# Mixture-of-experts block with gated attention: TensorE's filler products are taken out

**Profiler page.** The page is one execution under the profiler, slowest core; times in us unless marked ns, Lnnn a source line. Parts: engine busy times, 40 slices in busy tenths (PEclk is TensorE's granted clock), DMA queues, the critical chain, the costliest instruction groups (busy, mean ns, idle before and its releaser), DMA issues.

```text
span 76.0 us, 1238 instructions; the slowest of 8 cores (67.7 to 76.0 us)
## 1 busy us (share of the span) xinstructions
PE 71.1 (94%) x427; PEld 64.7 (85%) x427; DVE 44.4 (58%) x125; ACT 32.6 (43%) x60; POOL 29.3 (39%) x32
## 2 busy tenths in 40 slices
PE   4989999999999999999999999999999999999910
PEld 4978888997999999979899999999899899988700
DVE  0253899999938466484653398574754943660040
ACT  1502699489163706505089953454355033020020
POOL 5031236976949162361524093093623600000000
PEclk9999998888888888888888888888888888888885
DMA  0869999999998999999500000000000000000002
GB/s 6 147 137 288 304 296 281 310 316 312 217 52 216 354 340 322 294 280 338 208 12 0 0 0 0 0 4 9 0 0 0 0 0 0 0 0 0 0 0 69
DMA packets 5525, 9.71 MB, mean 128 GB/s; under 512 B 656, under 2 KB 2704, under 8 KB 5520
## 3 DMA queue, kind: packets, MB, share of 16 engines
q1 hardware_dynamic: 5232, 9.57, 44.1%
q10 hardware_dynamic: 288, 0.07, 0.4%
HBM read 9.51 MB, written 0.13 MB: 127 GB/s over the span
## 4 chain that ended last, share of the span: by engine, by line
PE 87%; DMA 3%; DVE 3%; POOL 1%; issue 1%; ACT 1%; DVEq 0%
PE psum L260 30%; PE psum L214 15%; PE psum L216 13%; PE psum L215 13%; PE psum L224 7%; DMA x_sb<-x 3%; PE psum L307 1%; POOL rstd L446 1%; PE psum L279 1%; PE psum L271 1%; PE psum L334 1%; PE psum L286 1%; DVE stats L471 1%; PE psum L321 1%; DVE yT L588 1%
## 5 line engine op out<-in xcount | busy, mean ns | idle before, releaser
L161 POOL TENSOR_TENSOR w_lo<-stage,w_hi 128x512 fp32r<-128x512 f32 x17 | 22.2, 1311 | 22.2 <-ACT w_hi L372 22.2
L260 PE MATMUL psum<-h,stage 128*128 128x256 f32 x88 | 26.2, 436 | 0.0
L214 PE MATMUL psum<-x,w_hi 128*128 128x256 f32 x76 | 26.2, 344 | 0.0
L483 DVE TENSOR_TENSOR h<-psum,route 128x512 f32<-128x512 f32 x19 | 13.1, 690 | 18.0 <-ACT psum L376 17.9
L216 PE MATMUL psum<-x,w_lo 128*128 128x256 f32 x76 | 23.1, 304 | 0.0
L215 PE MATMUL psum<-x,w_hi 128*128 128x256 f32 x76 | 23.1, 304 | 0.0
L376 ACT ACTIVATE psum<-psum 128x512 f32<-128x512 f32 x19 | 11.1, 582 | 22.4 <-PE psum L216 22.2
L260 PEld LDWEIGHTS psum<-h,stage 128*128 128x128 f32 x88 | 17.9, 222 | 2.1
L214 PEld LDWEIGHTS psum<-x,w_hi 128*128 128x128 f32 x76 | 16.7, 220 | 1.2 <-issue 0.7
L215 PEld LDWEIGHTS psum<-x,w_hi 128*128 128x128 f32 x76 | 16.8, 221 | 0.4
L216 PEld LDWEIGHTS psum<-x,w_lo 128*128 128x128 f32 x76 | 16.7, 220 | 0.0
(11 more groups left out here) (90 smaller groups left out, 43.5 us busy)
## 6 DMA issues: line engine op xcount, KB each, us to landing
stage<-w_all SPq DMA_DIRECT2D x14, 384.0 KB, 16.1
stage<-w_all SPq DMA_DIRECT2D x7, 256.0 KB, 6.7
stage<-w_all SPq DMA_DIRECT2D x2, 512.0 KB, 9.3
col_sb<-columns SPq DMA_DIRECT2D x1, 322.0 KB, 9.2
stage<-w_all SPq DMA_DIRECT2D x2, 128.0 KB, 4.4
x_sb<-x SPq DMA_DIRECT2D x1, 128.0 KB, 5.4
bqk_bc<-bias_row SPq DMA_DIRECT2D x1, 128.0 KB, 14.4
xT_sb<-xT SPq DMA_DIRECT2D x1, 128.0 KB, 16.0
```

The costliest lines, as they stand in the source:

```text
L161: eng.tensor_tensor(flat(w_lo, c % W_RING, 0, 2), flat(stage, c, 0, 2), flat(w_hi, c % W_RING, 0, 2).bitcast(F32), ALU.subtract).then_inc( ...
L214: nc.tensor.matmul(dst, hi, pair[:, 0, :], start=True, stop=False)
L260: last = nc.tensor.matmul(ffn_ps, stage[:, m, 2, b, :], h[:, m % H_RING, b * T:(b + 1) * T], start=(m == 0 and b == 0), stop=(m == PAIRS - ...
L483: nc.vector.tensor_tensor(h[:, n % H_RING, :].rearrange("p (b t) -> p b t", b=2), gate_ps[n % GATE_RING].rearrange("p (b t) -> p b t", b=2 ...
```

**Timings so far.**

- median of 3 runs: 78.28 us (78.21 to 78.84)
- the profiled execution's own time: 78.03 us
- its span (core 6, the slowest; all cores 67.7 to 76.0): 76.0 us
- PE busy: 71.1 us (94%), 427 instructions
- DVE / ACT / POOL busy: 44.4 / 32.6 / 29.3 us
- chain that ended last: PE 87%, DMA 3%, DVE 3%
- filler products (L266): 49, busy 5.4 us
- plain f32 gates and ups (L224): 24 records, busy 6.0 us

**Reference program.**

```python
x = layernorm(x)                                   # per core: 256 of 512 tokens, width 128
# linear attention over channels, one head
h = layernorm(x) * norm_w + norm_b
q, k, v = split(h @ qkv_w.T + qkv_b)
w = softmax(einsum('ncq,nck->nqk', q, k / sqrt(L)))
s = einsum('nqk,nck->ncq', w, v) @ proj_w.T + proj_b + x
# mixture of 16 experts, F = 352, top 8
logits = x @ router_w.T
vals, idx = top_k(logits, 8)
dense_w = scatter(softmax(vals), idx)
g = einsum('th,efh->etf', x, gate_w); u = einsum('th,efh->etf', x, up_w)
out_e = einsum('etf,ehf->eth', silu(g) * u, down_w)
y = einsum('te,eth->th', dense_w, out_e)
result = x_in + s * silu(y)
```

**Modification.** The 49 filler products go, and with them the tile of ones, its memset on VectorE and the wait on it. TensorE's first instruction is now the transpose of x's first chunk. Nothing else is changed.

```diff
--- before.py
+++ after.py
@@ -25,7 +25,6 @@
 DVE_LO = (3, 4)
 EARLY = 3
 LONE_LOADS = 8
-WARM_UP, WARM_MID, WARM_END = 40, 3, 6
 
 Z, GRAM, BIAS, KEYS, SCORES, MIX, FOLD, Z_T, OUT = 3, 5, 7, 9, 10, 14, 15, 16, 18
 BIAS_LOAD = 11
@@ -61,7 +60,6 @@
         gate_ps = [psum[:, r, :] for r in range(GATE_RING)]
         up_ps = [psum[:, GATE_RING + r, :] for r in range(UP_RING)]
         ffn_ps, misc = psum[:, 6, 0:T], psum[:, 7, :]
-        warm_ps = psum[:, 6, 0:P]
         x_ps = [up_ps[UP_RING - 1 - j][:, 0:P] for j in range(CH)]
 
         stage = sb("stage", [P, PAIRS, 3, 2, P])
@@ -83,7 +81,6 @@
         rr = sb("rr", [P, LT])
         z_shift = sb("z_shift", [P, LT])
         ident = sb("ident", [P, P])
-        warm = sb("warm", [P, P], mybir.dt.bfloat16)
         rt_raw = sb("rt_raw", [P, E])
         lg = sb("lg", [P, CH, E])
         lr = sb("lr", [P, CH, E])
@@ -123,7 +120,7 @@
         s_wload = [sem(f"s_wload{i}") for i in range(PAIRS)]
         s_wdown = [sem(f"s_wdown{i}") for i in range(2)]
         s_whi, s_wlo_dve, s_wlo_pool = sem("s_whi"), sem("s_wlo_dve"), sem("s_wlo_pool")
-        s_warm, s_ident, s_dve, s_pool = sem("s_warm"), sem("s_ident"), sem("s_dve"), sem("s_pool")
+        s_ident, s_dve, s_pool = sem("s_ident"), sem("s_dve"), sem("s_pool")
         s_ones, s_wide0 = sem("s_ones"), sem("s_wide0")
         s_var, s_rstd, s_vv, s_rr, s_zs, s_ln = sem("s_var"), sem("s_rstd"), sem("s_vv"), sem("s_rr"), sem("s_zs"), sem("s_ln")
         s_xpose, s_xhi, s_xlo, s_xnT = sem("s_xpose"), sem("s_xhi"), sem("s_xlo"), sem("s_xnT")
@@ -261,16 +258,10 @@
                                             start=(m == 0 and b == 0), stop=(m == PAIRS - 1 and b == 1))
                 last.then_inc(s_down, 1)
 
-            def keep_busy(k):
-                for _ in range(k):
-                    nc.tensor.matmul(warm_ps, warm[:, :], warm[:, :], start=True, stop=True)
-
             def transpose_x():
                 for j in range(CH):
                     pe.wait_ge(s_ln, j + 1)
                     nc.tensor.transpose(x_ps[j], xn[:, j, :], ident[:, :]).then_inc(s_xpose, 1)
-                    if j < CH - 1:
-                        keep_busy(WARM_MID)
 
             def router():
                 pe.wait_ge(s_xnT, CH)
@@ -333,11 +324,8 @@
                 pe.wait_ge(s_zTc, 1)
                 nc.tensor.matmul(misc[:, 0:T], fold[:, :], zT[:, :], start=True, stop=True).then_inc(s_U, 1)
 
-            pe.wait_ge(s_warm, 1)
-            keep_busy(WARM_UP)
             pe.wait_ge(s_ident, 1)
             transpose_x()
-            keep_busy(WARM_END)
             router()
             for n in range(PAIRS + LAG):
                 if n < PAIRS:
@@ -522,7 +510,6 @@
                 nc.vector.tensor_tensor(wide[:, :, :, E:PATTERNS], ex[:, :, :].rearrange("p j (q g) -> p j g q", g=GROUP),
                                         share.broadcast_to([P, CH, GROUP, CROSS]), ALU.mult).then_inc(s_dense, 1)
 
-            nc.vector.memset(warm[:, :], 1.0).then_inc(s_warm, 1)
             for j in range(CH):
                 dve.wait_ge(s_xown[j], 16)
             ln_stats(range(CH))
```

**Predicted.** TensorE was taken to bound the kernel from 7.38 us on. 78.28 us plus 1.9 for the slow start minus 0.5 for the later clock fall gave 79.7 us, range 78.5 to 81.0 us.

**Effect.** Run time went down by 6.2%.

The kernel after the change takes 73.58 us (median of 4 executions, 73.11 to 73.83) against 78.29 us before (78.21 to 78.84): ratio 0.938, interval 0.931 to 0.944. It is 4.7 us faster. The profiled execution took 73.43 us with a span of 71.4 us on core 6, so the time outside the span is 2.0 us, as before (78.03 - 76.0).

A forecast was written before the change was run, and what follows sets the result against it.

The forecast's parts named there:

- What bounds the kernel: From 7.38 us to the end: TensorE sets the end, 94% busy, with no slack on core 6 to absorb losses.
- The price of the slow start: First gates and ups without fillers: products at half speed cost 1.55 to 2.4 us, taken as 1.9 us.
- a fixed 4.8 us until the clock is up: Start of TensorE: 2.4 GHz comes 4.8 us after work begins, so at 10.5 us if counted from the transposes.
- The fall of the clock: One die, from 11.0 us: if it follows work done, it moves back up to 4.65 us; 0.5 of 0.9 us counted.
- The case that the prediction named as rare: Gentler start spares the slow die its fall; its 75.7 us become about 70, time near 72 us; no separate chance given.
- 0.81 in the half microsecond from 11.0 us: Slice from 11.0 us, one die only: the granted clock goes to 0.81, and that die ends 7.4 us later.
- priced each microsecond at the low clock with 0.19 us: Fall moved back by up to 4.65 us: 4.65 x 0.19 = 0.9 us gained, of which 0.5 us counted.

The follow-up runs named there:

- run 12: Not a follow-up run: "run" is a verb here, in "has core 6 run 12 of its 16 records slow".

**Why the prediction was wrong.**

It forecast 79.7 us, slower; measured were 73.58 us against 78.29 us.

**The main cause.** With the fillers every core began its gates and ups on real data straight at full clock, shortly behind products of constant ones, and about 4 us later (3.8 to 4.7) the granted clock fell to 0.81 on part or all of the cores and stayed there to the end. In the profiled execution before, one die fell and the other did not, and this cost the cores that it struck 7.4 us (medians of 75.7 against 68.3 us). Without the fillers the first products run at half rate, and the clock falls on no core in any of four executions. Four measurements carry it. With the fillers kept and only the operand of the first three pairs made constant, the kernel took 70.44 us. With all fillers kept and the first six real products spread out between further fillers, at about half their rate, it took 73.47 us and no clock fell. With only 10 fillers, too few to have the clock up, it took 73.76 us, again without a fall. With the fillers moved behind the router products, so that the gates begin at full clock but 5 us later, it took 83.28 us and the clock fell again, 3.9 to 4.7 us behind the first gates of the profiled cores. It isn't the amount of this work: without fillers and with six plain f32 pairs instead of three it took 73.48 us, with no fall. Nor is it plain products on real data at full clock as such: with a constant operand in the first three pairs and plain products on real data in the next three it took 70.45 us, with no fall. So what decides is how the load of real products sets in: the clock never fell where they came thinly or with a constant operand first.

**What bounds the kernel: right.** TensorE set the end. The slow start was paid in full: from the product behind the first 16 records of gates and ups to the end of the span it is 57.5 us on core 2 before and after.

**The price of the slow start: right in kind, too small.** Forecast were 1.9 us (between 1.55 and 2.4 us). The die that had kept its clock went from a median of 68.3 to 70.4 us, 2.1 us, but the cores differ: the first 16 records of gates and ups took 5.09 to 6.25 us instead of 3.70 us, and the slowest core sets the time. On core 6 the gates began at 7.83 us, 0.45 us later than before and than forecast, and took 2.55 us longer, 3.0 us in all. In the kernel's time the same shows as 3.1 us: 73.58 us without fillers against 70.44 us with fillers, a constant operand and no fall. The assumption of a fixed 4.8 us until the clock is up was the weak point in this. An estimate from the records (0.43 us apart at half rate, 0.22 us at full rate, 0.4 us of tail) has core 6 run 12 of its 16 records slow and come up near 13.0 us, 7.1 us behind its first transpose; core 2, by the same division, came up near 10.2 us, 4.9 us behind it. The Trainium skill (TensorE: Matmul & The Clock Gate, Part 1) says that this moment varies by about half a microsecond either way from run to run, since the hardware's observation doesn't start anew with the kernel. The trace agrees that it varies, but by more: 4.9 and 7.1 us on two cores of one execution, on which TensorE had paused once behind its first products.

**The fall of the clock: the step that failed.** The prediction took the fall as coming in any case and asked only how far it would move back, for which it counted 0.5 us, with 0.9 us at most. In fact it did not come: 7.4 us on the cores concerned instead of 0.5, and 7.8 us in the kernel's time, as the run with the constant operand shows (78.28 to 70.44 us). Sum with the measured terms: 78.3 + 2.1 - 7.4 = 73.0 us, and with the slowest core standing 1.0 us above its die's median after (71.4 against 70.4 us) but only 0.3 us before (76.0 against 75.7 us), 73.7 us; measured 73.58 us. The case that the prediction named as rare, a gentler start that spares the fall, with a time near 72 us, was the one that came, 1.6 us above that figure; 1.1 us of it is the slow start of core 6 (3.0 us instead of 1.9).

Two readings in that step were also loose. It read 0.81 in the half microsecond from 11.0 us, whose mean is 0.88; the 0.81 stands in the windows behind it. And it priced each microsecond at the low clock with 0.19 us, the drop of the clock. The fall made the rest of the kernel 65.1 us long instead of 57.5 us, 0.13 us for each microsecond of work, so that a fall moved back by the 4.65 us by which TensorE's first work comes later would be worth an estimated 0.6 us, and not 0.9 us.

**What could have been read.** The trace before held the hint: the fall came 4 us behind the first gate, and the granted clock then stood at 0.81 for the 60 us that were left. A clock that falls once, early, and never comes back can be a switch that something threw, and a change at the start may well not throw it. The prediction treated it as a charge on work done.

The Trainium skill (TensorE: Matmul & The Clock Gate, Seeing it yourself) names a peak-current limit that takes a whole die to 13/16, 81%, within about 5 to 20 us of a third core starting dense matmuls, holds it while the load lasts, and isn't set off by all-ones operands. By this section of the Trainium skill the fall would have come after the change too. The trace agrees on the level (0.81) and on its staying; the delay, 3.8 to 4.7 us behind a core's first gate, is a little shorter. No clock fell while the moving operand was constant (70.44 us with it in the first three pairs), which agrees too, but none fell on the real data behind it either. The runs differ from it on two more points. Falls struck pairs of cores as well as whole dies. And it is not unavoidable: after the change, and in five variants of it and of the kernel before, all eight cores ran these matmuls to the end with mean granted clocks of 0.988 to 1.0, in all 24 executions.

**What stays open.** Why a given core falls is not settled by its own start. In the profiled execution before, die 0 began its gates at the same full rate (16 records in 3.70 us) and kept its clock, and so did six cores in two of the four executions with the fillers behind the router products. What the runs show is that every fall had such a start ahead of it. A half-rate stretch of about 3 to 5 us, or one of real weights with a constant operand, was enough to keep the clock; how short it may be, how much lower the rate must be, and whether real data on fp32r products from the very start would throw the switch, was not tried. That the quantity behind it is the chip's current is the reading of the Trainium skill (the same section); no run here measured it.

**What to carry to other kernels.**

Look at the granted clock of every core before counting what a warm-up of TensorE buys: being at full clock at the first real product was worth 3.1 us of the kernel's time here and brought a fall that cost 7.8 us. Where all cores start dense work at once, try letting the load rise over some microseconds, with products that are needed anyway at the slow clock or mixed with constant ones, and time it on all cores together. In this kernel both ways gave the same time (73.58 and 73.47 us); 70.44 us was reached only with the real x left out of three pairs. A clock that falls early and never returns is a yes-or-no event of its own: give it a branch with its full price in the forecast, instead of a share of it.

**What the runs showed of the hardware.**

- The fall does not strike whole dies only. In 14 further executions of the kernel before, 12 had all eight cores at mean clocks of 0.82 to 0.85, and two had six cores there while the other two, numbers 0 and 1 or 6 and 7, kept 0.994 to 1.0. With the fillers behind the router products, two of four executions had it on cores 2 and 3 alone, and one on all but cores 6 and 7. The time changes little with the number struck (77.8 to 79.0 us before, 82.7 to 83.4 us there), since one struck core is enough.
- A core whose clock stands at 0.81 isn't slower by that whole share: the rest of the kernel behind the first 16 records took 65.1 instead of 57.5 us, 13% more, and its fp32r records come 0.134 us apart instead of 0.119 us.
- A mean granted clock near 1.00 does not say that TensorE runs at 2.4 GHz: 16 records of core 6 before and 8 after, in equal windows of 3 us, both stand beside 1.00.
